# Two buffers for the projected parts of a transformer layer, and another layout for v in memory

### Which function is being tuned?

```python
def _L0_attn_ref(X, q_proj, k_proj, v_proj, o_proj):
    q = jnp.einsum('hkd,bsd->bhsk', q_w, X)
    k = jnp.einsum('hkd,bsd->bhsk', k_w, X)
    v = jnp.einsum('hkd,bsd->bhsk', v_w, X)
    scores = jnp.einsum('bhqk,bhsk->bhqs', q, k) * scale      # causal mask, softmax -> attn
    attn_out = jnp.einsum('bhqs,bhsk->bhqk', attn, v)
    return jnp.einsum('hdv,bhsv->bsd', o_w, attn_out)
x = _layernorm(x + _L0_attn_ref(x, ...))
x = _layernorm(x + _L0_ffn_ref(x, ...))   # full attention on x, plus the two best of 8 experts
```

### Which lines change?

In layer 1 the tiles `part` and `v` get a second buffer (`nb` = 2), and the semaphores of their stores are doubled, so that tile t waits for the store of tile t - 2. Layer 2 keeps one (`nb` = 1). In both layers the four stores of v of a tile become one of 544 KB, issued when all four pieces are there. The array in HBM is laid out anew: for a token the 16 heads of a sequence lie side by side (1088 bytes), where 4 heads did (272 bytes). `attend` still loads 4 heads at a time, 272 bytes a row, from the new places.

```diff
-        self.vs = nc.dram_tensor("v_ones", [B, NG, NKB, P, G * VW], F32).ap()
+        self.vs = nc.dram_tensor("v_ones", [NKB, P, B * NG, G * VW], F32).ap()
...
-        self.part = sb("part", [P, 4, PARTS, QT], F32R)
+        self.nb = 2 if layer == 1 else 1
+        self.part = sb("part", [P, self.nb, 4, PARTS, QT], F32R)
...
-        self.v = sb("v", [P, SUB, H, VW], F32)
+        self.v = sb("v", [P, self.nb, SUB, H, VW], F32)
...
-            act.wait_ge(self.stored_part[n], at(r, 32 * NT, 32 * t))
+            act.wait_ge(self.stored_part[n][t % self.nb], at(r, 32 * NT // self.nb, 32 * (t // self.nb)))
...
-                act.wait_ge(self.stored_v, at(r, 64 * NT, 64 * t))
+                act.wait_ge(self.stored_v[t % self.nb], at(r, 16 * NT // self.nb, 16 * (t // self.nb)))
...
-        for s in range(SUB):
-            alone(sp, k)
-            sp.wait_ge(self.v_copied, at(r, SUB * NT, SUB * t + s + 1))
-            to = k.vs[bass.ds(r, 1), :, t * SUB + s, :, :].rearrange("b g p e -> p (b g) e")
-            sp.dma_start(to, self.v[:, s, :, :].rearrange("p (g j) e -> p g (j e)", g=NG)).then_inc(self.stored_v, 16)
+        u = t % self.nb
+        alone(sp, k)
+        sp.wait_ge(self.v_copied, at(r, SUB * NT, SUB * (t + 1)))
+        to = k.vs[t * SUB:(t + 1) * SUB, :, bass.ds(r * NG, NG), :].rearrange("s p g e -> p s (g e)")
+        sp.dma_start(to, self.v[:, u, :, :, :].rearrange("p s h e -> p s (h e)")).then_inc(self.stored_v[u], 16)
...
-            src = vs_f[bass.ds(r, 1), c * SUB:(c + 1) * SUB, :, :].rearrange("b n p e -> p (b n) e")
+            src = k.vs[c * SUB:(c + 1) * SUB, :, bass.ds(r, 1), :].rearrange("n p o e -> p n (o e)")
```

More of the change, by code:

```diff
@@ L244, in __init__ @@
         self.split = sem("split")
-        self.stored_part = [sem(f"stored_part{n}") for n in range(4)]
+        self.stored_part = [[sem(f"stored_part{n}_{u}") for u in range(self.nb)] for n in range(4)]
         self.v_ready = sem("v_ready")
         self.v_copied = sem("v_copied")
-        self.stored_v = sem("stored_v")
+        self.stored_v = [sem(f"stored_v{u}") for u in range(self.nb)]
         self.norm_ready = sem("norm_ready")
@@ L301, in act_tiles @@
             act.wait_ge(self.qk_ready, at(r, 4 * NT, 4 * t + n + 1))
-            act.wait_ge(self.stored_part[n], at(r, 32 * NT, 32 * t))
+            act.wait_ge(self.stored_part[n][t % self.nb], at(r, 32 * NT // self.nb, 32 * (t // self.nb)))
             bias = self.bias[:, n:n + 1] if self.layer == 2 else 0.0
-            nc.scalar.activation(self.part[:, n, 0, :], ps[:, n, :], ACT.Identity, bias=bias).then_inc(self.part_ready, 1)
+            nc.scalar.activation(self.part[:, t % self.nb, n, 0, :], ps[:, n, :], ACT.Identity, bias=bias).then_inc(self.part_ready, 1)
             if n == 0:
@@ L314, in act_v @@
             if s == 0:
-                act.wait_ge(self.stored_v, at(r, 64 * NT, 64 * t))
-            nc.scalar.activation(self.v[:, s, :, 0:DK], ps[:, 4 + s, 0:D].rearrange("p (h e) -> p h e", e=DK),
+                act.wait_ge(self.stored_v[t % self.nb], at(r, 16 * NT // self.nb, 16 * (t // self.nb)))
+            nc.scalar.activation(self.v[:, t % self.nb, s, :, 0:DK], ps[:, 4 + s, 0:D].rearrange("p (h e) -> p h e", e=DK),
                                  ACT.Copy).then_inc(self.v_copied, 1)
@@ L324, in dve_v @@
             if s == 0:
-                dve.wait_ge(self.stored_v, at(r, 64 * NT, 64 * t))
-            nc.vector.tensor_tensor(self.v[:, s, :, 0:DK], ps[:, 4 + s, 0:D].rearrange("p (h e) -> p h e", e=DK),
+                dve.wait_ge(self.stored_v[t % self.nb], at(r, 16 * NT // self.nb, 16 * (t // self.nb)))
+            nc.vector.tensor_tensor(self.v[:, t % self.nb, s, :, 0:DK], ps[:, 4 + s, 0:D].rearrange("p (h e) -> p h e", e=DK),
                                     bias[:, :].rearrange("p (h e) -> p h e", e=DK), ALU.add).then_inc(self.v_copied, 1)
@@ L332, in dve_split @@
         for n in range(4):
-            high = self.part[:, n, 0, :].bitcast(F32)
+            high = self.part[:, t % self.nb, n, 0, :].bitcast(F32)
             dve.wait_ge(self.part_ready, at(r, 4 * NT, 4 * t + n + 1))
@@ L337, in dve_split @@
             if self.layer == 2:
-                nc.vector.scalar_tensor_tensor(self.part[:, n, 1, :], ps[:, n, :], self.bias[:, n:n + 1], high, ALU.add,
+                nc.vector.scalar_tensor_tensor(self.part[:, t % self.nb, n, 1, :], ps[:, n, :], self.bias[:, n:n + 1], high, ALU.add,
                                                ALU.subtract).then_inc(self.split, 1)
             else:
-                nc.vector.tensor_tensor(self.part[:, n, 1, :], ps[:, n, :], high, ALU.subtract).then_inc(self.split, 1)
+                nc.vector.tensor_tensor(self.part[:, t % self.nb, n, 1, :], ps[:, n, :], high, ALU.subtract).then_inc(self.split, 1)
     def dve_norms(self, dve, r, t):
@@ L388, in sp_store @@
                 to = dst[bass.ds(r, 1), HM * (n % 2):HM * (n % 2) + HM, part * DK:(part + 1) * DK, t * QT:(t + 1) * QT]
-                sp.dma_start(to.rearrange("b h i s -> (b h) i s"), self.part[:, n, part, :].bitcast(F32)).then_inc(self.stored_part[n], 16)
+                sp.dma_start(to.rearrange("b h i s -> (b h) i s"), self.part[:, u, n, part, :].bitcast(F32)).then_inc(self.stored_part[n][u], 16)
     def sp_store_shift(self, sp, r):
@@ L403, in lead @@
                "dve": ((self.split, 4 * NT), (self.norm_read, 2 * NT), (self.shift_step, 4)),
-               "sp": tuple((x, 32 * NT) for x in self.stored_part) + ((self.stored_v, 64 * NT), (self.stored_shift, 32))}
+               "sp": tuple((x, 32 * NT // self.nb) for p in self.stored_part for x in p)
+               + tuple((x, 16 * NT // self.nb) for x in self.stored_v) + ((self.stored_shift, 32),)}
         for s, n in per[which]:
@@ L408, in sp_end @@
     def sp_end(self, sp):
-        for x in self.stored_part:
-            sp.wait_ge(x, at(B - 1, 32 * NT, 32 * NT))
-        sp.wait_ge(self.stored_v, at(B - 1, 64 * NT, 64 * NT))
+        for parts in self.stored_part:
+            for x in parts:
+                sp.wait_ge(x, at(B - 1, 32 * NT // self.nb, 32 * NT // self.nb))
+        for x in self.stored_v:
+            sp.wait_ge(x, at(B - 1, 16 * NT // self.nb, 16 * NT // self.nb))
         sp.wait_ge(self.stored_shift, at(B - 1, 32, 32))
@@ L537, in _ @@
             def _(dve):
-                nc.vector.memset(pr.v[:, :, :, DK:VW], 1.0).then_inc(pr.set, 1)
+                nc.vector.memset(pr.v[:, :, :, :, DK:VW].rearrange("p u s h e -> p (u s h) e"), 1.0).then_inc(pr.set, 1)
                 pr.lead(dve, "dve")
@@ L741, in attend @@
         ms_f = k.ms.rearrange("b (g p e) s -> e (b g) p s", p=G // 2, e=2)
-        vs_f = k.vs.rearrange("b g n p e -> (b g) n p e")
         NQD, NKD = 6, 5
```

### What did one profiled run look like?

The page is one execution under the profiler, slowest core; times in us unless marked ns, Lnnn a source line. Parts: engine busy times, 40 slices in busy tenths (PEclk is TensorE's granted clock), DMA queues, the critical chain, the costliest instruction groups (busy, mean ns, idle before and its releaser), DMA issues. The chain is left out here.

```text
span 4026.8 us, 74015 instructions
## 1 busy us (share of the span) xinstructions
PE 3772.8 (94%) x24512; PEld 1526.9 (38%) x24512; DVE 1100.5 (27%) x2838; ACT 3169.9 (79%) x3771; POOL 151.8 (4%) x172
## 2 busy tenths in 40 slices
PE   6649999999999979999989999999999999999998
PEld 5532223233323357878762222222222222222222
DVE  3333222222222258887870000100011000100001
ACT  3338999899998922222219999999999999999998
POOL 2211000000000000000000000000000000000000
PEclk9868999999999989999999999999999999999999
DMA  6663121212212123222221111110011111111110
GB/s 178 203 178 76 47 61 45 62 45 57 55 53 59 30 56 90 71 90 73 82 70 38 31 37 39 49 37 23 25 45 44 37 33 29 41 34 37 33 34 22
DMA packets 255206, 236.58 MB, mean 59 GB/s; under 512 B 156808, under 2 KB 165392, under 8 KB 254928
## 3 DMA queue, kind: packets, MB, share of 16 engines
q1 hardware_dynamic: 251920, 223.49, 21.0%
q0 software_dynamic: 3136, 11.54, 0.9%
HBM read 140.56 MB, written 94.37 MB: 58 GB/s over the span
## 5 line engine op out<-in xcount | busy, mean ns | idle before, releaser
L885 ACT ACTIVATE prob<-ps 128x1024 f32<-128x1024 f32 (+3 forms) x3328 | 2915.2, 1139 | 124.1 <-PE ps L815 119.0
L829 PE MATMUL ps<-prob,v_keys 128*17 128x512 f32 (+2 forms) x13312 | 1700.0, 583 | 32.0 <-DVE prob L904 26.6
L815 PE MATMUL ps<-q_stack,k_stack 49*128 49x512 f32 (+3 forms) x6656 | 1413.9, 473 | 64.6 <-DMA q_stack<-minus_shift 30.7
L815 PEld LDWEIGHTS ps<-q_stack,k_stack 49*128 49x128 f32 x6656 | 597.4, 186 | 1627.1 <-ACT prob L885 1515.5
L948 DVE COPY o_sb<-ps 128x512 f32<-128x512 f32 x128 | 88.5, 692 | 1592.6 <-PE ps L829 1592.6
L829 PEld LDWEIGHTS ps<-prob,v_keys 128*17 128x17 f32 x13312 | 221.7, 95 | 470.0 <-issue 392.3
L904 DVE TENSOR_TENSOR prob<-prob,mask 128x256 f32<-128x256 f32 x512 | 215.0, 441 | 544.8 <-ACT prob L885 539.9
L1371 DVE SCALAR_TENSOR_TENSOR x<-ps,comb,x 128x256 f32<-128x256 f32 x464 | 223.6, 482 | 32.6 <-PE ps L95 12.2
L95 PE MATMUL ps<-we_high,x1t_high 128*128 128x512 f32 x512 | 207.8, 406 | 7.9 <-DVE x L1371 7.9
L95 PE MATMUL ps<-we_low,x1t_high 128*128 128x512 f32 x512 | 202.3, 395 | 0.0
L1228 ACT ACTIVATE x1t_high<-ps 128x512 fp32r<-128x512 f32 x32 | 17.4, 595 | 214.7 <-PE ps L1115 214.7
(11 more groups left out here) (124 smaller groups left out, 2030.1 us busy)
## 6 DMA issues: line engine op xcount, KB each, us to landing
q_parts<-part SPq DMA_DIRECT2D x128, 256.0 KB
k_parts<-part SPq DMA_DIRECT2D x128, 256.0 KB
k_stack<-k_parts SPq DMA_DIRECT2D x256, 128.0 KB, 2.8
q_stack<-q_parts SPq DMA_DIRECT2D x256, 128.0 KB
v_ones<-v SPq DMA_DIRECT2D x128, 136.0 KB, 4.9
v_keys<-v_ones SPq DMA_DIRECT2D x128, 136.0 KB, 2.9
k_stack<-k_parts SPq DMA_DIRECT2D x256, 64.0 KB, 2.6
q_stack<-q_parts SPq DMA_DIRECT2D x256, 64.0 KB
```

The source lines that it names most:

```text
L815: last = nc.tensor.matmul(ps[:, 2 * (u % NSC) + e, w0:QT], kst[rows, half, kb * P:(kb + 1) * P], qst[rows, half, t * QT + w0:(t + 1) * QT] ...
L829: last = nc.tensor.matmul(ps[32 * j:32 * j + VW, 6 + t % 2, w0:QT], vt[:, kb, j, :], prob[:, (2 * n + j // 2) % NPR, j % 2, w0:QT], start= ...
L885: nc.scalar.activation(prob[:, u % NPR, :, w0:QT], ps[:, sc:sc + 2, w0:QT], ACT.Exp, scale=SCALE).then_inc(probs_ready, 1)
```

### What were the times without the change?

| | value |
|---|---|
| Time, median of 3 runs | 4015.31 us (4015.24 to 4018.52) |
| Profiled execution: own time / span | 4028.52 us / 4026.8 us |
| TensorE matmul busy | 3772.8 us (94%) |
| ScalarE busy | 3169.9 us (79%) |
| VectorE busy | 1100.5 us (27%) |
| DMA, mean rate | 59 GB/s |
| DMA packets, of these under 512 B | 255206, 156808 |

### What did the forecast say?

The prediction took waits for single store buffers to bound the first projections; second buffers and one v transfer would save about 3.9 us for each of 16 tiles, some 62 us, giving 3955 us, range 3930 to 3988.

### What happened to the run time?

Run time stayed within half a per cent, up by 0.21%.

| | before | after |
|---|---|---|
| Time, median of 9 runs | 4017.56 us (4012.03 to 4023.47) | 4025.63 us (4019.44 to 4030.93) |
| Ratio, 95% interval | | 1.0021 [1.0012, 1.0029] |
| Span of the profiled execution | 4026.8 us | 4029.1 us |
| DMA packets under 512 B | 156808 | 89736 |

A forecast was written before the change was run, and what follows sets the result against it.

The forecast's parts named there:

- the stage waited in turns: First projections, about 20 to 278 us: TensorE busy 171.1 of 258 us, mean DMA share 0.66, so neither full.
- 132.8 us of waits for stores: ScalarE, first projections: waits for k, q and v stores, 8.3 us a tile, should nearly vanish with second buffers.
- the store queue would be the next limit: First projections, after the buffer waits: two tiles take 29.0 us of the queue, from 150.46 to 179.48.
- v's small rows: Store queue: four v stores take up to 6.80 us of issuing; one transfer with a quarter of the rows removes most.
- 11 to 11.5 us a tile: First projections: expected pace after the change, against 14.5 to 15.3 us a tile; some 62 us gained over 16 tiles.
- TensorE's part: First projections: what remains is TensorE, 171.1 / 16 = 10.7 us a tile at granted clock 0.82, perhaps less at fuller clock.
- The prediction's adverse case: Stores limited by the DMA engines' real rate, waits only move, v loads slow attention; about 4030 us; chance of slower 0.03.
- Its second half: Both attention stages: loads of v, whose rows now lie apart in memory, slow them; part of the case at about 4030 us.
- its 4030 us: Whole kernel: time forecast if stores are limited by the DMA engines' real rate and v loads slow attention.

### Why was the prediction wrong?

The main cause of the outcome: the stores of q and k parts, and not the waits for their buffers, set the pace of the first projections. Each store writes to 8 heads x 16 rows and runs with about eight packets in flight on a core with 16 DMA engines. By an estimate that is 16 rows of 84 ns on each of eight engines, 10.75 us for the eight stores of a tile, with the loads of x and the v stores on top. With the rows reordered so that the outermost dimension of the destination is 16 and fifteen or more packets are in flight for three quarters of the time, and everything else as in the changed kernel, the kernel took 3940.9 us, a ratio of 0.980 to before, and the mean rate between 30 and 180 us rose from 198 to 301 GB/s.

**What bounds the stage.** The prediction said that TensorE (busy 171.1 of 258 us) and DMA (mean share 0.66) were both far from full, so that the stage waited in turns. This is the step that failed. The share is a mean over 16 engines, and a transfer that uses eight of them shows 0.5 at its full speed. The signs were in the profile before: in its DMA view long stretches at a share of 0.5 and 175 to 205 GB/s, and SyncE's issues back to back.

**The waits on ScalarE.** The prediction took 132.8 us of waits for stores and expected a second buffer to take nearly all of it away. They came to 118.6 us. With second buffers for the parts and one for v they came to 130.1 us, all of it at v. A second buffer lets the copy run ahead while one store lands; here the copies had to wait for the pace of the whole queue, and for that it does nothing. The first tiles ran 9.1 us apart until the extra buffers were used up, and then the waits were back. With the second buffers alone the kernel came out level (0.9998, interval 0.9987 to 1.0010): ScalarE's last copy came 13.9 us sooner and the stage ended at the same moment, 282.8 us.

**The queue after the change.** The prediction saw that the store queue would be the next limit, and took v's small rows for its slow part: 6.80 us to issue four v stores. The v packets did get cheaper (the durations of a tile's v packets add up to 28 us instead of 51), and with v in its new rows, in four transfers and with second buffers, the kernel was faster than before by 0.4% (0.9962), where the second buffers alone had given nothing (0.9998). But the long v issues were at least in part the queue being full with q and k stores: with v at 0.92 us the time showed up in the q stores, 7.27 us for four instead of 4.45.

**The pace afterwards.** Forecast were 11 to 11.5 us a tile from TensorE's own busy time. Measured, from the first to the sixteenth group of k stores, were (275.27 - 31.70) / 15 = 16.2 us, against 15.5 before (the prediction had put the pace before at 14.5 to 15.3). The estimate of TensorE's part was sound: with the stores on all engines the pace was (183.81 - 30.15) / 15 = 10.2 us, at a granted clock of 0.95 between 30 and 180 us.

**Why it is slower and not level.** The stage ends 11.6 us later in the traces, and the medians differ by 8 us. Sending v in one transfer of 544 KB instead of four costs this and more: with four, the changed kernel was 0.6% faster, 0.4% below the kernel before. It is not that the transfer waits for all four copies, since in the trace one v store was issued at 168.23 us whose v had been copied at 145.62. With the single transfer a load of x lands after 10.6 instead of 6.8 us (medians of four and five loads), and a 2048-byte packet takes 98 instead of 94 ns in the mean. Over 128 such packets of a tile on each of eight engines that is 0.5 us a tile, by estimate 8 us of the stage; the rest of the difference between these two traces is not accounted for. Why one large transfer does this to its neighbours stays open. With single buffers the same transfer and the longer rows together came out level (0.9998); whether the transfer costs time there too, and the rows win it back, was not separated.

**The other side.** The prediction's adverse case, that the stores are limited by the real rate of the engines, so that waits only move, is what happened, with the rate of eight engines and not of sixteen; slower had been given 3 chances in 100. Its second half did not happen: the loads of v with rows that lie apart landed after 2.8 us (median), 2.9 before. So it was partly luck that its 4030 us was only 4 us off: the loss came from the single v transfer, which it did not name.

### What carries over to other kernels?

Before giving a stage more buffers, ask whether its waits are for latency (one store takes a while to land) or for throughput (all stores together take longer than the computing): if the queue's issues stand back to back and the computing already runs ahead of it, another buffer fills once and changes nothing after that. Read a mean DMA share together with the shapes of the transfers: here 0.5 over a stretch with eight packets in flight was the full speed of these stores, and the cure was a destination whose outermost dimension is 16 instead of 8, got by the order in which the rows are produced. "Fewer, larger transfers" is two changes, longer rows and joined transfers, and each is to be measured: here, with second buffers, longer rows gained 0.4% and joining four transfers into one lost 0.6%.

### What did the runs show of the hardware that was not expected?

- With the 128 rows of each q and k store in another order, same bytes and same places, the stage moved 301 instead of 198 GB/s. A 2048-byte packet took 84 ns (median) with eight in flight and with sixteen, so the typical packet is no slower at 300 GB/s. The rule of the Trainium skill, page "DMA: Bandwidth & Descriptors", section "Why a DMA increments its semaphore by 16 and not by 1", on how many engines a transfer uses, agrees with the packets in flight.
- The mean duration of such a packet was 93 to 98 ns: 3 to 5 in 100 take 200 ns and more. In the kernel before with stores on all engines and v in 272-byte rows it was 109 ns, and 7 in 100 took that long.
- A transfer of 544 KB lands after 11.5 us (median) in a full queue, one of 136 KB after 4.0 us, and the loads of x that share the queue after 10.6 and 6.8 us. The reason stays open.
- In the projections TensorE's granted clock was higher where it worked more: 0.84 between 30 and 180 us in the changed kernel, with TensorE busy for 106 of 150 us, and 0.95 with 140 of 150 us. In the attention stage it was between 0.92 and 1.00 at about the same work (48 to 50 of each 50 us from 400 to 550 us).
